# Reordering one pipelined turn of a token-mixing stage on three engines

**Profile.** The page is one execution under the profiler, slowest core; times in us unless marked ns, Lnnn a source line. Parts: engine busy times, 40 slices in busy tenths (PEclk is TensorE's granted clock), DMA queues, the critical chain, the costliest instruction groups (busy, mean ns, idle before and its releaser), DMA issues.

```text
span 1218.4 us, 20676 instructions
## 1 busy us (share of the span) xinstructions
PE 982.9 (81%) x5877; PEld 635.7 (52%) x5878; DVE 715.4 (59%) x2218; ACT 577.5 (47%) x1184; POOL 505.0 (41%) x598
## 2 busy tenths in 40 slices
PE   0687887877888888787888875289998999989995
PEld 0233454443554444444455553167776667767774
DVE  2567896877886879687887853266661222212121
ACT  3357665755765757575766531033333322333330
POOL 5123314424333423432333232133337777775463
PEclk9789998998998989898999976599999999999997
DMA  5500006145145425505420252133412222122220
GB/s 131 154 14 14 10 31 32 22 26 40 15 26 40 18 23 40 40 11 29 27 27 8 21 48 31 27 105 95 138 41 59 52 55 55 46 55 78 56 70 22
DMA packets 49630, 55.76 MB, mean 46 GB/s; under 512 B 23532, under 2 KB 41800, under 8 KB 49556
## 3 DMA queue, kind: packets, MB, share of 16 engines
q1 hardware_dynamic: 28148, 19.60, 18.3%
q0 software_dynamic: 16768, 30.12, 9.5%
q10 hardware_dynamic: 4640, 5.13, 1.4%
HBM read 35.01 MB, written 20.97 MB: 46 GB/s over the span
## 4 chain that ended last, share of the span: by engine, by line
PE 48%; DVE 23%; issue 11%; ACT 8%; POOL 5%; DMA 2%; another core or an unknown queue 1%; SPq 1%; POOLq 1%; DVEq 0%; ACTq 0%
DVE xbc L1231 12%; PE mm L923 6%; PE mm L927 5%; PE cx L1059 5%; PE yb L1059 4%; PE mm L1047 4%; PE misc L938 4%; PE mm L1043 4%; ACT rows_s L661 3%; PE sg L1043 3%; PE tp L965 3%; ACT xbc L636 2%; PE tp L967 2%; POOL out_dram L534 2%; PE sg L843 2%
## 5 line engine op out<-in xcount | busy, mean ns | idle before, releaser
L1231 DVE SCALAR_TENSOR_TENSOR xbc<-mm,cw,xbc 128x508 f32<-128x508 f32 (+2 forms) x240 | 175.2, 741 | 43.7 <-ACT xbc L636 37.3
L923 PE MATMUL mm<-xt_a,win_a 128*128 128x512 f32 x256 | 156.9, 698 | 44.2 <-DVE xbc L1231 39.9
L796 ACT ACTIVATE ht<-mm,b1s 128x256 f32<-128x256 f32 x102 | 44.6, 471 | 227.1 <-PE sg L1047 224.2
L453 POOL TENSOR_TENSOR ybuf<-ybuf,zs 128x384 f32<-128x384 f32 x64 | 64.5, 1008 | 195.5 <-DVE ybuf L1264 195.2
L515 POOL DMA_INDIRECT xg<-hr_dram,ids x80 | 78.5, 982 | 110.3 <-DVE res L1527 59.5
L636 ACT ACTIVATE xbc<-mm,cb,cw 128x512 f32<-128x512 f32 x80 | 58.7, 774 | 122.9 <-PE mm L927 112.8
L938 PE MATMUL misc<-wo,ybuf 128*128 128x192 f32 x384 | 81.8, 370 | 31.4 <-DVE hr L1279 26.3
L534 POOL DMA_INDIRECT out_dram<-osb,ids_s x80 | 81.5, 1018 | 57.3 <-DVE osb L1537 34.2
L1537 DVE TENSOR_TENSOR osb<-cx,res 128x192 f32<-128x192 f32 x40 | 14.3, 357 | 146.8 <-PE cx L1059 145.3
L938 PEld LDWEIGHTS misc<-wo,ybuf 128*128 128x128 f32 x384 | 71.3, 214 | 47.1 <-DVE hr L1279 30.1
L1251 DVE SCALAR_TENSOR_TENSOR mix<-dec,cbm 128x768 f32<-128x768 f32 x64 | 76.6, 1197 | 21.8 <-ACT dec L622 21.8
(11 more groups left out here) (232 smaller groups left out, 2122.4 us busy)
## 6 DMA issues: line engine op xcount, KB each, us to landing
hr_dram<-hr SPq DMA_DIRECT2D x16, 768.0 KB
w2s<-in_w2c_dram SPq DMA_DIRECT2D x4, 576.0 KB, 8.8
w2s_u<-in_w2u_dram ACTq DMA_DIRECT2D x4, 576.0 KB
w1a<-in_w1c_dram SPq DMA_DIRECT2D x4, 384.0 KB, 7.1
w1a_u<-in_w1u_dram ACTq DMA_DIRECT2D x4, 384.0 KB
xg<-hr_dram,ids POOLq DMA_INDIRECT x80
out_dram<-osb,ids_s POOLq DMA_INDIRECT x80
gath<-in_table_dram,gidx POOLq DMA_INDIRECT x64
```

Source lines behind the costliest of these rows:

```text
L923: mmul(mm[m % 2][:, :], win_a[:, column(m):column(m) + P], xt_a[:, p, :], start=True, stop=False)
L1231: ins = stt(out=dst_[:, :, back:L], in0=src[:, :, 0:L - back], scalar=cw[:, m, TAPS - 1 - back:TAPS - back], in1=dst_[:, :, back:L], op0=A ...
```

**Timings so far.**

- median of 3 runs: 1224.91 us (1218.81 to 1227.88)
- the profiled execution: time, span: 1220.38 us, 1218.4 us
- PE, PEld busy: 81%, 52% of the span
- DVE, ACT, POOL busy: 59%, 47%, 41% of the span
- granted TensorE clock, mean of the execution: 0.925 of full speed

**Task.**

```
h = quantised_table[x]                                  # 64 x 128 x 192
n = layernorm(h)
z, xBC, dt = split(n @ in_proj_w.T)                     # 384, 640, 6 columns
dt  = softplus(dt + dt_bias)
xBC = silu(causal_conv4(xBC) + conv_b)                  # x 384, B 128, C 128
a   = cumsum(dt * A)                                    # running sums, 6 heads
y   = ((C B^T) * exp(a_l - a_s) masked) @ (x * dt) + D * x
y   = rmsnorm(y * silu(z)) * norm_w
h   = h + sigmoid(gate1) * (y @ out_proj_w.T) + n       # the residual
h   = h + mixture_of_experts(layernorm(h))              # two sets of 4 experts
```

**Change tried.** On VectorE residual(0) comes ahead of softplus, and residual(1) ahead of pick. On TensorE step_sums comes ahead of project(7), and the transposes of the last 64 dimensions are written once, where a matmul with the identity wrote them a second time to the upper partitions. ScalarE copies them from tp twice, to the lower and to the upper half of xt_b. ScalarE's running-sum copies come ahead of the silus. project(0) waits for xt_a alone, and project(1) for xt_b as well.

```diff
 # ScalarE, from_tp
-                        nc.scalar.copy((xt_a, xt_b)[half][:, g % 2, :], tp[:, :]).then_inc(s_xt, 1)
+                        for r in ((0,), (0, DB))[half]:
+                            last = nc.scalar.copy((xt_a, xt_b)[half][r:r + rows, g % 2, :], tp[0:rows, :])
+                        last.then_inc(s_xt, 1)
...
                 if t + 1 < NG:
                     rounded(t + 1)
+                sum_rows()

                 silus()
                 start(6)
                 from_tp(g1, 1, 0)
                 start(7)
                 from_tp(g1, 1, 1)
-                sum_rows()
...
 # TensorE, project
-                    if m == 0:
-                        pe.wait_ge(s_xt, 2 * (g2 + 1))
+                    if m < 2:
+                        pe.wait_ge(s_xt, 2 * g2 + 1 + m)
...
 # TensorE, to_tp
                         last = nc.tensor.transpose(tp[0:rows, j * L:(j + 1) * L], src, ident[:, :])
-                        if k == 1 and half == 1:
-                            last = mmul(tp[DB:P, j * L:(j + 1) * L], src, ident[:, :], start=True, stop=True)
...
                 out_product(1)
                 to_tp(g1, 1, 0)
+                step_sums()
                 project(7)
                 to_tp(g1, 1, 1)
                 y(3)
-                step_sums()
                 prefixes()
...
 # VectorE
                 weights(2)
                 conv(4)
+                residual(0)
                 softplus()
-                residual(0)
                 y(2)

                 weights(3)
+                residual(1)
                 pick()
-                residual(1)
                 stats2()
```

**Outcome.** The edit cost 4.4% of the run time.

The changed kernel takes 1278.12 us (median of 10, 1271.59 to 1287.91) against 1225.81 us for the kernel before (median of 10): a ratio of 1.044, 95% interval 1.040 to 1.048. It is slower by about 52 us. The profiled execution has a span of 1279.0 us against 1218.4, and the mean granted clock of TensorE fell from 0.925 to 0.855.

A forecast was written before the change was run, and what follows sets the result against it. Hand-overs between TensorE, VectorE and ScalarE were taken to bound the first stage. Per turn, 3.5 us lost, 2.0 won and 0.3 for the clock gave 1.8, over about 15 turns 27, shaded to 20: 1245 us, range 1208 to 1270.

The forecast's parts named there:

- the row copies ahead of the silus would make ScalarE the hand-over that sets the turn: First stage, turn's close: seven running-sum copies, about 2.6 us, precede ScalarE's silus and delay the copy that releases TensorE.
- the copy to xt_a would land 3.5 us later: Turn's close: ScalarE's copy releasing TensorE lands at about 489.3 instead of 485.8 us, TensorE idle some 6 us before.
- The sum itself: Copy's landing time: sum ready about 481, then rows 2.6, load 1.28, silu 2.34, short operations 1.7, giving about 489.3.
- 2.0 us would be won behind the copy: TensorE, each turn: four doubling matmuls with gaps go, about 1.2 us, and the border wait for running-sum rows, about 0.8.
- the half-clock stretch would move to the turn's close: TensorE's drop to clock 0.50, now in part of the turns, would follow the idle at the close in most.
- it costs 0.3 us more a turn: The price put on the clock drop moving to the turn's close: 0.3 us in each turn.
- The shading from 27 to 20 us: The first-stage loss of 27 us was cut to 20, since rows_s and the clock may overlap better.
- The way to the other side: Earlier residual ends half-clock stretches, about 3 us in over half the turns: about 1211 us; over 1% faster had chance 0.22.
- the gains of the residual's move: Turn's close: TensorE's wait for the residual behind softplus, 2.02 us, goes, yet the turn still gets slower.
- the sum: Loss per first-stage turn: 3.5 us lost against 2.0 won, plus 0.3 for the clock, 1.8 us in all.

**Why the prediction was right in direction and too small.**

The main cause of the measured loss is the clock that TensorE loses while it waits for ScalarE. With the running-sum copies ahead of the silus, TensorE idles 5.85 us a turn before the copy to xt_a that releases its transposes. In 12 of 15 turns the granted clock then stands at 0.50 for the 7 us behind the release, and in most of them for nearly 14, on work that TensorE does without a gap and that the next convolution waits for. When that idle was filled with six products whose results nobody reads, and nothing else was changed, the kernel took 1222.0 us in place of 1278.1 us, 1.004 of the kernel before in place of 1.044.

A turn is cut here at ScalarE's instructions: the first and the last convolution seed (the five that start the convolution of a group), and the copy to xt_a. Where no single turn is named, the numbers are means of 14 turns.

Point by point:

- **That the row copies ahead of the silus would make ScalarE the hand-over that sets the turn: right.** With them alone put back behind the silus the kernel took 1216.8 us, 0.990 of the kernel before; with them and the running sums alone moved ahead in the kernel before, 1336.9 us, 1.086.
- **That the copy to xt_a would land 3.5 us later, with TensorE idle some 6 us ahead of it: right in kind, the lateness overstated by nearly half.** The idle is 5.85 us. Counted from the last convolution seed the copy lands 2.39 us later (15.79 against 13.40 us). The sum itself was off: 481 us and its terms of 2.6, 1.28, 2.34 and 1.7 give 488.9 us and not 489.3, so 3.1 us later. In the turn that carried it I had the running sums done 9.4 us after the last seed (481 less 471.6). In the turn of the changed kernel that was measured, ScalarE took them up after 8.0 us (469.48 less 461.46). From there the chain was as predicted: the copies, the load, the silus and three short operations took 7.7 us to the release (predicted 7.9).
- **That 2.0 us would be won behind the copy: right in sum, but only at full clock, and by luck in its parts.** With the idle filled, the stretch from the copy to the next first seed fell from 9.91 us before to 7.67, a gain of 2.24. So lateness and gain nearly cancel: 2.39 against 2.24. The parts were 1.2 us for the second write of the transposes and 0.8 for TensorE's wait for the row copies. From the release of the transposes to the end of the products that follow them (L874 before, L876 after), one turn took 3.10 us before (485.82 to 488.92) and 1.44 with the idle filled (488.96 to 490.40), so the second write was worth some 1.7. TensorE's wait for the row copies shows only once in the kernel before between 220 and 700 us, with 0.9 us.
- **That the half-clock stretch would move to the turn's close and come in most turns: right. That it costs 0.3 us more a turn: wrong, and this is the step that failed.** It cost 5.18 us a turn there: 12.85 us from the copy to the next first seed in the changed kernel against 7.67 with the idle filled. The 0.3 had no working of its own; I had treated it as the same stretch in another place, at about the price of 3 us that it had before. Before, in the one window at 0.50 that I had read, it lasted about 6 us and struck one out-product (4.21 us in place of 2.22) and the transposes behind it. Now it struck all of TensorE's back-to-back work from its release to the next convolution seed, in a chain with no slack: the first two products of project took 2.05 and 2.08 us in one turn, and 1.11 and 1.12 in one with the idle filled.
- **The shading from 27 to 20 us: wrong in direction.** The loss was 52 us.
- **The way to the other side, that no half-clock stretch comes back (1211 us): did not come about.** Over 14 turns the mean granted clock fell from 0.94 to 0.82.
- **That the gains of the residual's move would be lost to the rest: right.** The 21.4 us that TensorE waited for the residual in 12 turns are gone, and with the row copies put back behind the silus the kernel was 1% faster than before (interval 0.983 to 0.996).
- **What the sum left out:** the stretch from the first to the last seed, in which the change moves no instruction of TensorE or ScalarE, went from 18.76 to 17.52 us. It made the loss smaller by 1.24 us a turn; why is not shown.

In one sum per turn: 2.39 later, 2.24 won, 5.18 lost to the clock, 1.24 won between the seeds, 4.09 us in all. Times 14 turns that is 57 us; measured were 52.

The Trainium skill says the same of the mechanism in "TensorE: Matmul & The Clock Gate", section "HAM oscillation — how this bites in real kernels": a kernel whose TensorE waits between its bursts of products begins each burst at half clock and pays again in every round. There the wait is for a DMA; here it is for ScalarE, 5.85 us long, with a clock of 0.50 behind it in 12 of 15 turns. The trace agrees. The Trainium skill gives an activation table load 1283 ns in "ScalarE: Activation LUTs", section "What ACT_TABLE_LOAD costs"; the trace has 1.28 us. The load stayed in the chain: in the trace of the changed kernel it comes behind the row copies, at 472.05 us, and the silu starts when it ends.

**What to carry to other kernels.**

When a change moves a wait of TensorE, price the clock as well as the wait: find how long TensorE will sit idle, and then add up the TensorE work behind it that has no slack, at half clock. An idle of 5.85 us cost another 5.2 us here although the hand-over itself was nearly free. To tell a late hand-over from a lost clock, fill the idle with products that nobody reads and leave the order as it is; and count first how many rows of the trace one product has, since here it was two.

**What the runs showed of the hardware that was not expected.**

In most turns the clock did not return for long while TensorE worked. In the turn shown TensorE was busy all of the 14 us from 477.21 to 491.21 us, without one gap, and the granted clock was 0.50 throughout. In others it came back earlier: of the 12 turns that began so, two took 10.8 us from TensorE's release to the next first seed, and ten 13.1 to 13.4.

TensorE also stands still in the middle of its small side products, on nothing that the profile shows. One such place, in the kernel with the row copies put back, as timeline and as windows:

```profile
410.69 0.41 PE L895 MATMUL tp<-x2t_b,wr_b 64*32 64x128 f32 x5
413.93 0.31 PE L895 MATMUL tp<-x2t_b,wr_b 64*32 64x128 f32 x2 [2.83 <-issue]
420.52 0.40 PE L895 MATMUL tp<-x2t_b,wr_b 64*32 64x128 f32 x1 [6.29 <-issue]
```

```profile
408.00:412.00 4.00, 3.10 (x67) 1.91 (x66) 3.86 (x6) 3.29 (x8) 2.27 (x3) 1.00 1.27 7
412.00:416.00 4.00, 0.31 (x2) 0.10 (x1) 2.17 (x7) 0.00 (x0) 0.00 (x0) 0.83 0.95 20
416.00:420.00 4.00, 0.00 (x0) 0.00 (x0) 0.00 (x0) 0.00 (x0) 0.00 (x0) 0.50 0.75 42
420.00:424.00 4.00, 3.48 (x9) 2.23 (x10) 0.00 (x0) 0.46 (x1) 0.00 (x0) 0.50 0.44 105
```

The products at 410.69 to 420.9 us are one unbroken list in the program. Within it TensorE stands for 2.83 and 6.29 us, and the DMA share (the column ahead of the last) reads 0.75 to 1.27 in the windows from 408 to 420 us; a store of 768 KB to hr_dram was issued at 401.21 us. The clock drops to 0.50 during the stall and is still there behind it.

Such stalls lengthen the stretch from the first to the last seed, which is 15.2 us at its shortest, and they differ from kernel to kernel: waits of TensorE with no releaser came to 6.3 us over 11 turns of the changed kernel and to some 37 over 11 turns with the row copies put back, where the stretch means are 17.5 and 21.7 us. They are only part of that excess; work at half clock behind them adds to it, and the rest was not worked out. So differences of 1 to 4 us a turn between these kernels lie in a stretch that the change does not reorder on TensorE. That the store is the cause of the stalls was not tested.
